# Value matmuls of a key tile: one block with 512 columns in place of two blocks with 256

## The edit

The value matmuls take all 512 queries at once and stand in one block behind scores 0 and 1. The block behind scores 2 and 3 is gone, so that scores 2 and 3 of one step and 0 and 1 of the next follow each other without values between. The last two key tiles of a head are likewise done in steps 0 and 1 of the next head.

```diff
-            def values(g, t, half):
+            def values(g, t):
 
-                if half == 0:
-                    pe.wait_ge(s_pr, NJ * (KB * g + t + 1))
-                cols = slice(half * QC // 2, (half + 1) * QC // 2)
+                pe.wait_ge(s_pr, NJ * (KB * g + t + 1))
                 for j in range(NJ):
-                    mm = pe.matmul(ps_o[32 * j:32 * j + VE, cols], value_rows(g, t),
-                                   probs[:, (KB * g + t) % PROBS, j, cols],
-                                   start=(t == 0 and half == 0), stop=(t == KB - 1), skip_group_check=True)
-                if t == KB - 1 and half == 1:
+                    mm = pe.matmul(ps_o[32 * j:32 * j + VE, :], value_rows(g, t), probs[:, (KB * g + t) % PROBS, j],
+                                   start=(t == 0), stop=(t == KB - 1), skip_group_check=True)
+                if t == KB - 1:
                     mm.then_inc(s_pv, 1)
...
                     if t >= 2:
-                        values(g, t - 2, 0)
+                        values(g, t - 2)
                     elif g:
-                        values(g - 1, KB - 2 + t, 0)
-                        if t == 1:
-                            values(g - 1, KB - 1, 1)
+                        values(g - 1, KB - 2 + t)
                     scores(t, 2)
                     maxima(t, 1, 0)
                     scores(t, 3)
                     maxima(t, 1, 1)
-                    if t >= 2:
-                        values(g, t - 2, 1)
-                    elif t == 0 and g:
-                        values(g - 1, KB - 2, 1)
 
             for g in range(NG):
                 head(g)
             for t in range(KB - 2, KB):
-                for half in range(2):
-                    values(NG - 1, t, half)
+                values(NG - 1, t)
```

## The computation

```python
xn = _layernorm(x)
q, k, v = (xn @ w.T for w in (w_q, w_k, w_v))         # 16 heads of 16
scores = jnp.einsum('bqhd,bkhd->bhqk', q, k) * 0.25
weights = jax.nn.softmax(scores, axis=-1)
out = jnp.einsum('bhqk,bkhd->bqhd', weights, v)       # -> concat
y = x + concat @ w_o.T + quant(xn) @ quant(weight).T + bias
```

## The kernel as it stood

| | before |
|---|---|
| time, median of 3 runs | 2764.41 us (2759.23 to 2767.1) |
| profiled execution: time, span | 2764.78 us, 2762.9 us |
| granted TensorE clock | 0.987 over the span, 1.00 from 500 to 2600 us |
| busy: TensorE, VectorE, ScalarE | 2652.4 us (96%), 2471.1 us (89%), 2432.2 us (88%) |
| value matmuls (L876) | 16384 instructions of 256 columns, first start 284.7 us, last 2738.2 us |
| maximum reductions (L1111) | 2048, mean 1214 ns; VectorE idle before them 137.0 us, all until a maximum product |
| exponentials (L703) | 4096, mean 596 ns; ScalarE idle before them 133.8 us |
| score matmuls (L911) | 4096 of 512 columns; TensorE idle before them 19.3 us, 16.8 of it until an exponential |
| maximum matmuls (L801) | 4096 of 512 columns; TensorE idle before them 45.2 us, 40.5 of it until a reduction |

### One profiled run, no edit

The page is one execution under the profiler, slowest core; times in us unless marked ns, Lnnn a source line. Parts: engine busy times, 40 slices in busy tenths (PEclk is TensorE's granted clock), DMA queues, the critical chain, the costliest instruction groups (busy, mean ns, idle before and its releaser), DMA issues.

```text
span 2762.9 us, 64436 instructions
## 1 busy us (share of the span) xinstructions
PE 2652.4 (96%) x26384; PEld 749.0 (27%) x26384; DVE 2471.1 (89%) x2453; ACT 2432.2 (88%) x4669; POOL 861.8 (31%) x1380
## 2 busy tenths in 40 slices
PE   6778999999999999999999999999999999999988
PEld 3334222222222222222222222222222222222223
DVE  5555999999999999999999999999999999999971
ACT  4444999999999999999999999999999999999986
POOL 2111323333223333233332333323332333323341
PEclk9889999999999999999999999999999999999999
DMA  3332011011111111111111111111111111111201
GB/s 117 115 115 86 23 33 33 24 28 33 31 33 33 35 39 42 44 40 33 38 45 44 39 33 39 45 44 39 32 40 44 44 37 35 41 44 42 71 21 55
DMA packets 126525, 124.91 MB, mean 45 GB/s; under 512 B 42171, under 2 KB 109115, under 8 KB 125751
## 3 DMA queue, kind: packets, MB, share of 16 engines
q1 hardware_dynamic: 126231, 120.80, 15.7%
HBM read 85.59 MB, written 34.46 MB: 43 GB/s over the span
## 4 chain that ended last, share of the span: by engine, by line
PE 88%; ACT 5%; DMA 3%; DVE 2%; issue 1%; POOL 1%; SPq 0%; POOLq 0%; DVEq 0%; ACTq 0%
PE ps_o L876 40%; PE ps_s L911 36%; PE ps_m L801 3%; ACT probs L703 3%; PE ps_s L901 2%; PE ps_s L766 2%; DMA probs<-x 2%; PE ps_s L894 2%; ACT o_raw L693 1%; PE ps_m L784 1%; PE ps_s L886 1%; DVE bn L1047 1%; DMA sums<-o_raw 1%; DVE maxes L1111 0%; DVE a_tail L1072 0%
## 5 line engine op out<-in xcount | busy, mean ns | idle before, releaser
L1111 DVE TENSOR_REDUCE maxes<-ps_m 128x1 f32<-128x1024 f32 x2048 | 2354.0, 1214 | 137.0 <-PE ps_m L801 137.0
L703 ACT ACTIVATE probs<-ps_s 128x512 f32<-128x512 f32 x4096 | 2215.9, 596 | 133.8 <-PE ps_s L911 102.8
L801 PE MATMUL ps_m<-kop,qop 48*128 48x512 f16 x4096 | 1255.9, 383 | 45.2 <-DVE maxes L1111 40.5
L876 PE MATMUL ps_o<-probs,vall 128*17 128x256 f32 x16384 | 1273.1, 385 | 0.0
L911 PE MATMUL ps_s<-qop,kop 50*128 50x512 f16 x4096 | 1248.3, 382 | 19.3 <-ACT probs L703 16.8
L911 PEld LDWEIGHTS ps_s<-qop,kop 50*128 50x128 f16 x4096 | 258.7, 93 | 912.6 <-ACT probs L703 768.8
L876 PEld LDWEIGHTS ps_o<-probs,vall 128*17 128x17 f32 x16384 | 280.3, 95 | 760.6 <-issue 385.5
L801 PEld LDWEIGHTS ps_m<-kop,qop 48*128 48x128 f16 x4096 | 241.5, 94 | 87.0 <-DVE maxes L1111 65.9
L509 POOL TENSOR_SCALAR shift_unit<-negmax 128x16 f32<-128x16 f32 x64 | 13.0, 204 | 673.6 <-DVE negmax L1122 673.6
L559 POOL TENSOR_TENSOR f_sum<-f_sum,f_quant 128x256 f32<-128x256 f32 x48 | 34.7, 723 | 516.4 <-ACT f_quant L714 516.4
L628 ACT ACTIVATE split<-ps_s 128x512 f16<-128x512 f32 x64 | 38.2, 597 | 94.7 <-PE ps_s L766 94.7
(11 more groups left out here) (133 smaller groups left out, 1198.9 us busy)
## 6 DMA issues: line engine op xcount, KB each, us to landing
qop<-parts SPq DMA_DIRECT2D x384, 64.0 KB, 2.2
kop<-parts SPq DMA_DIRECT2D x384, 64.0 KB, 2.2
parts<-split SPq DMA_DIRECT2D x64, 256.0 KB, 2.2
probs<-x SPq DMA_DIRECT2D x16, 512.0 KB, 3.9
f_x<-x SPq DMA_DIRECT2D x64, 128.0 KB, 2.2
attn<-o_raw SPq DMA_DIRECT2D x252, 32.0 KB, 1.7
a_raw<-attn SPq DMA_DIRECT2D x48, 128.0 KB
a_inv<-inverses SPq DMA_DIRECT2D x96, 64.0 KB
```

The lines of the kernel that those rows point to most:

```text
L703: act.activation(probs[:, (KB * g + t) % PROBS, j], score_bank(g, t, j), ACT.Exp, scale=SCALE).then_inc(s_pr, 1)
L801: mm = pe.matmul(bank, qop[MAX_ROW:MAX_ROW + KR, s, tile * P:(tile + 1) * P], kop[MAX_ROW:MAX_ROW + KR, s, (2 * p + c) * QC:(2 * p + c + 1 ...
L876: mm = pe.matmul(ps_o[32 * j:32 * j + VE, cols], value_rows(g, t), probs[:, (KB * g + t) % PROBS, j, cols], start=(t == 0 and half == 0), ...
L1111: dve.tensor_reduce(maxes[:, par, tile, p:p + 1], ps_m[:, bank], AX.XY, ALU.max).then_inc(s_mx, 1)
```

## Expected

The wait for a score bank was to bound the step at 2.38 us: 1024 x 0.19 = 195 us, against it perhaps 20 us for VectorE, plus extra products' waits, taken as +180 us. Likeliest 2945 us, range 2880 to 3000.

## On the chip

Run time went up by 6.5%.

The changed kernel takes 2942.88 us (2941.3 to 2946.3, 4 runs) against 2765.76 us before (2759.23 to 2767.58, 4 runs). The ratio is 1.0646 with a 95% interval of 1.0629 to 1.0664: slower by 177 us.

A forecast was written before the change was run, and what follows sets the result against it.

The forecast's parts named there:

- The circle: Steady step with three score banks: 0.43 + 0.60 + 0.05 + 0.31 + 0.99 = 2.38 us, against 2.19 us before.
- The size of the value block: TensorE's merged value block: roughly 0.99 us, from twice the 0.56 us block less both sides of a switch.
- two sides of a switch: TensorE between score pairs and values: one side costs about 0.08 us, from 0.31 us before values against 0.23 us.
- the other side: If the bank is free in time, VectorE's 2.27 us per step binds, kernel near 2670 us; chance of faster 0.10.
- 195 us for 1024 steps: Ring wait in the steps: each of 1024 grows by 0.19 us over the old step, 195 us in all.
- the extra products: Products that also take a ring bank after the fourth score: each waits some 0.2 us more.
- 20 us for VectorE: Set against the loss: some old steps already ran at VectorE's pace, perhaps 20 us.

## Review

### Why the prediction was right

**Outcome.** I forecast 2945 us in a range of 2880 to 3000 us, slower with a chance of 0.86. Measured were 2942.88 us, slower by 177 us (ratio 1.0646, interval 1.0629 to 1.0664). The forecast difference was 180 us.

**The main cause.** One value block per step leaves scores 2, 3, 0 and 1 in a row, and the score banks are three. The fourth score needs the bank of the first, so it waits until the exponential of the first, whose input had only just been written, is done. In the changed kernel's steady steps the fourth score comes 0.63 us behind the third, where the others are 0.22 us apart. That the bank is the cause is shown by one more bank for the ring with the same instructions, in two kernels that both take each row maximum over half of its keys so that a bank is free: the time went from 2937.2 to 2512.1 us. In the old order the same bank was worth 38 us.

**The circle.** I forecast that the step would last as long as a circle of five terms, from the first score over its exponential, the release of the bank, the fourth score and the values back to the next first score: 2.38 us in place of 2.19 us. The changed kernel's step is 2.38 us (1516.10 to 1518.48), and the terms are there: score at 1517.09, exponential at 1517.51, its end at 1518.11, fourth score at 1518.16, values at 1518.48, next run 0.99 us later.

**The size of the value block.** I estimated 0.99 us from twice the 0.56 us block less two sides of a switch of 0.08 us each. That working gives 0.96 us; with it the step would have been 2.35 us and its loss over 1024 steps 164 us in place of 195 us. It measured 0.99 us, so the last 0.03 us of the estimate were right by luck. With the old matmuls of 256 columns put back to back in the new place the block took 0.99 us too, and the kernel 2948.1 us: the time goes by the place of the block, not by its width. The Trainium skill, in "TensorEngine Tiling (Array Packing)", section "Key Properties", says that a change of the tiling mode drains TensorE. The rows agree as far as they go: from one pair of score and maximum product to the next 0.22 us pass, from a pair to the values 0.31 us. No run took the switch alone apart.

**VectorE as the next wall.** I named as the other side that, with the bank free in time, VectorE's 2.27 us per step would bind and the kernel would end near 2670 us. With the fourth bank and reductions of full length again (each over its 512 values twice) it measured 2709.4 us, with VectorE on 70% of the chain that ended last. The mechanism is as I had it; the time was 39 us too low. VectorE still idles 45.1 us before these reductions, which is of that size. While the bank wait was there, halving the maxima gave only 6 us.

**The terms that were off.** The sum of 180 us is closer than its parts, and that is luck. I took 195 us for 1024 steps that each grow by 0.19 us, took off 20 us for VectorE and ended at 180 us, which leaves 5 us for the extra products.

(1) VectorE. Halving the reductions in the old order gave 36 us (2768.0 to 2731.5 us), in the new order 6 us. So 30 us, not 20, were to be taken off.

(2) The steps. I counted all 1024 as changed, but in the old order one step per head already had the run of four and its wait. Steps 1 and 2 of a head (counted from 0) together took 5.16 us before (1498.88 to 1504.04) and take 5.35 us now (1501.73 to 1507.08): one growth of 0.19 us for two steps. That is 64 x 0.19 = 12 us too much.

(3) The extra products. I said that they wait some 0.2 us each and then gave them 5 us. From the fourth score to the quantised product 0.49 us pass now against 0.32 us before, 0.17 us more. First the kernel before, then the changed one:

```profile
1506.45 0.38 PE L911 MATMUL ps_s<-qop,kop 50*128 50x512 f16 x1
...
1506.77 0.83 PE L894 MATMUL ps_s<-w_parts,f_qT 128*128 128x256 bf16 x6
```

```profile
1510.09 0.39 PE L908 MATMUL ps_s<-qop,kop 50*128 50x512 f16 x1
...
1510.58 0.83 PE L891 MATMUL ps_s<-w_parts,f_qT 128*128 128x256 bf16 x6
```

A step with one of the two output products likewise went from 2.82 us (1525.21 to 1528.03) to 3.18 us (1529.69 to 1532.87), 0.17 us beyond the 0.19 us of a plain step. The two transposes of a head add nothing: the first stood 0.49 us behind its score before as well (1501.68 to 1502.17), and the step with the second grew by 0.14 us (2.44 us, 1484.24 to 1486.68, to 2.58 us, 1526.67 to 1529.25), no more than a plain one. That makes one such product in each of the first 16 heads and three in the other 48: (16 x 1 + 48 x 3) x 0.17 = 27 us.

As an estimate, 195 - 30 - 12 + 27 = 180 us, beside the 177 us measured.

One head of each kind gives the same size. From the first transpose of a head to that of the next a late head takes 41.46 us (1505.43 to 1546.89) and took 38.54 us (1502.17 to 1540.71), 2.92 us more; an early one 39.87 us (526.20 to 566.07) against 37.49 us (510.79 to 548.28), 2.38 us more: 48 x 2.92 + 16 x 2.38 = 178 us.

**Where the gain went.** Merging the blocks does save TensorE time: with four banks and halved maxima the new order is 181 us faster than the old one (2512.1 against 2693.2 us), and its step falls to 1.94 us. With three banks and the same work it is 206 us slower (2937.2 against 2731.5 us): the saving is lost in the wait. A full fourth bank could not be tried on the whole kernel: the ring takes three banks, the maxima four and the values one. The Trainium skill, in "PSUM — Partial Sum Buffer", section "Specifications (TRN2)", gives 8 banks per partition, and these are 8. No kernel that computes the whole row maxima with four ring banks was run.

### What to carry to other kernels

Before merging or moving work in an engine's order, count how many producer steps come in a row against the buffers of the ring. In this kernel the run became one longer than the ring, so its last step waited for a consumer that had only just begun, and the whole latency from a score to the free bank (0.43 + 0.60 + 0.05 us) stood in the step, though no engine was busy all the time. The work that had stood between the producers was not in the way: it covered that latency.

A circle can be added up beforehand from a few rows of the old trace, at best from a place where the old kernel already meets it once. Price it beside the next wall, here VectorE's 2.27 us. At equal work, with halved maxima, the merge loses 206 us with three banks and wins 181 us with four: one buffer decides it.

### What was unexpected on the chip

Matmuls of 256 and of 512 columns cost the same per column: 16 instructions with 256 and 8 with 512 both took 0.99 us in one block, and the kernels 2948.1 and 2942.9 us. So the saving of the merge, which shows once the fourth bank is there, doesn't come from fewer instructions; that it is the switch between score pairs and values fits the rows but was not taken apart.

The mean exponential was 604 ns in the changed kernel, 596 ns before, and 626 ns with four banks and halved maxima, where exponentials run nearly without a gap. Why they read longer there was not looked into.
